# Batch routing placed earlier and in pairs, a drain two steps shorter, and quantizers that convert to 8 bit integers

## The chip, the core and the metric

The kernel runs on one core of a Trainium2 chip. The metric is the device time of one execution in microseconds (us). Before the change three runs took 914.68, 917.12 and 919.01 us, with a median of 917.12 us. The engines named below are PE (TensorE, matrix products), DVE (VectorE), ACT (ScalarE), POOL (GpSimd) and the DMA queues that SP (SyncE) and POOL issue into.

## The reference

The input x has 64 batches of 64 tokens with 128 features, so 4096 tokens. Four residual layers follow each other, each on a layer norm of x:

```
x = x + attention0(norm(x), ctx, mask)   # 16 heads of 64, scores + mask, softmax, output product
x = x + ffn0(norm(x))                    # layer norm with gain, then two quantized products
x = x + attention1(norm(x), ctx)         # 16 heads of 8, biases on q, k, v, o
x = x + ffn1(norm(x))                    # 8 experts, the best 2 of each token
```

The quantized product of ffn0 rounds its activations and its weights:

```
amax = max(quantile(abs(x), 0.995), 1e-5)
s = 127 / amax
q = clip(round(x * s), -128, 127) / s        # activations, a quantile over the whole tensor
# weights: clip(round(w / gamma), -1, 1) * gamma with gamma = mean(abs(w)) + 1e-5
h = gelu(quant(h) @ quant_w(w1).T);  out = quant(h) @ quant_w(w2).T
```

The expert layer of ffn1 picks two experts for each token:

```
logits = x @ router_w;  top_vals, top_idx = top_k(logits, 2);  importance = softmax(top_vals)
for each chosen expert e: y = (silu(x @ w1[e]) * (x @ w3[e])) @ w2[e]
out = sum of importance * y
```

## The kernel before

Tokens lie in 32 tiles of 128. Each engine runs its own program, written out by hand in program order, and waits on semaphores of the others; an engine never overtakes a waiting instruction of its own. So what an engine issues behind a waiting instruction waits too. The program has five stages.

**Attention 0** runs over the 32 tiles. **The quantized layer** then searches a quantile, runs the first product (`first_product`, eight groups of 512 tokens), searches a second quantile and runs the second product (`second_product`, again eight groups). In the first product ACT makes the integers of a group in two passes: `scale0` (L699) multiplies by the scale and adds 1.5 * 2^23, which rounds, and `whole0` (L704) takes that number off again and writes bf16. DVE clips them (L1204), PE transposes them and multiplies, ACT applies gelu (L708) and DVE keeps the eight largest values of each stretch with MAX8 (L1216). In the second product ACT scales four chunks of 512 (L747); then ACT brings two of them to bf16 (L755) and DVE clips those (L1238), while DVE brings the other two to bf16 (L1235) and clips them (L1241). PE multiplies (L1683), and DVE adds the result to x (L1246) and takes the statistics of four tiles (L866).

**Attention 1** runs in steps (`step1` on PE, ACT and DVE, `heads1` on POOL). Step t works on several tiles at once: scores and softmax of tile t, transposed probabilities of tile t-1 (PE L1528, ACT L790), their product with v for tile t-2 (PE L1730), the output product of tile t-3 (PE L1737 and L1761), the addition to x for tile t-4 (DVE L1265), its statistics, the norm of tile t-5 (DVE L1295), its transpose for the router (PE L1757) and, one step on, its logits (PE L1749). The exponential of tile t is ACT L819. POOL makes per step the normalised x of a later tile (L540, L542), the masked keys (L511) and one reciprocal root (L550). For tiles from `NARROW` on, the keys are masked in halves and the scores take two rounds.

**Routing** is done in batches of 8 tiles (`BATCH`), hung into these steps. For batch b: ACT copies its logits; `choose(b, 0)` and `choose(b, 1)` on DVE (6 instructions each) find the best and the second best expert; `choose(b, 2)` counts tokens per expert along the batch; PE forms running ranks (`rank`, L1696 to L1698); ACT copies them; `place(b)` on DVE (9 instructions, L1355 to L1363) gives each token row its slot. `tables` on DVE (18 instructions in three parts) then tells which expert each block of 128 slots belongs to, once for the batches 0 and 1 (phase 0) and once for 2 and 3 (phase 1). POOL scatters each token's row to its two slots in DRAM: 64 indirect DMAs (L581), as many per step as `ROW_STEPS` says.

**The expert stage** loops over 40 pairs of blocks, 20 per phase. SP loads a pair's rows (L408); a phase's first load waits for all 32 scatters of the phase and its table. PE transposes them (L1774), ACT and DVE split them in a high and a low part (L834, L1400), PE multiplies (L1790 to L1792), ACT applies silu (L843, its first call loads a table), DVE multiplies the gate (L1420), PE transposes and multiplies again (L1802, L1813), DVE scales the result (L1430), and POOL scatters it back to DRAM with two indirect DMAs per pair (L599). At the end SP loads the two parts of every token and DVE adds them.

The steps of attention 1 before `DRAIN` (35) run ahead of this loop; the later ones, up to 39, are taken into it, two per pair. The order of POOL is: the steps with their scatters, the scatters of batch 2, the results of the pairs 0 and 1, the 16 scatters of batch 3 (which wait for `place(3)`), and then the results of the pairs 2 to 39.

## Time and profile before

The table gives the profiled execution: 916.61 us, with 914.8 us from its first to its last instruction.

| what | value |
|---|---|
| device time of the profiled execution | 916.61 us |
| span in the profile | 914.8 us |
| median of three runs | 917.12 us |
| PE busy | 755.2 us, 83% |
| DVE busy | 661.9 us, 72% |
| ACT busy | 497.0 us, 54% |
| POOL busy | 462.5 us, 51% |
| chain that ended last, by engine | PE 63%, DVE 15%, ACT 9%, issue 7% |
| mean granted TensorE clock | 0.892 |

Busy shares are means over all stages, and each stage has another limit, so they say little on a change in one stage. The chain is followed back from the last instruction to what released it; "issue" in it is time in which an engine waited for nothing that the profile shows. A row of a timeline gives the start and the duration of one instruction or of several of a kind, and in brackets how long the engine had been idle before it and who released it.

### The profile page before, as it was taken

What the parts mean: (1) busy time and instruction counts of PE and PEld (TensorE: products, weight loads), DVE (VectorE), ACT (ScalarE), POOL (GpSimd) and SP (SyncE); (2) the same over time, 40 slices, a digit from 0 to 9 for tenths busy, and PEclk for the clock granted to TensorE, in tenths of its full rate; (3) what the DMA queues carried; (4) which work ended last, traced back from release to release, by engine and by line L of the source; (5) the groups of instructions that cost most, each with busy time, mean ns of one, the idle gap of its engine ahead of it and who ended that gap; (6) DMA issues with size and microseconds to landing.
All of it is one profiled execution on the core that took longest, in us unless ns stands there. A gap on an engine that the chain in (4) does not pass through costs nothing.

```text
span 914.8 us, 18684 instructions
## 1 busy us (share of the span) xinstructions
PE 755.2 (83%) x5895; PEld 562.0 (61%) x5895; DVE 661.9 (72%) x1677; ACT 497.0 (54%) x946; POOL 462.5 (51%) x526
## 2 busy tenths in 40 slices
PE   5699999999999999943577457999989778999980
PEld 5567777777777777631234344666767556777760
DVE  2867777777777777877698696888996836655572
ACT  2555555555555555420783586888775535444430
POOL 0434455554445554530000128997597584777771
PEclk9999999999999999975787656999995759999995
DMA  9722222322222210020000201000000032332355
GB/s 232 163 63 63 64 65 64 81 71 65 62 62 62 62 33 4 2 93 0 1 1 1 93 0 47 2 1 2 8 25 25 28 88 56 94 91 78 89 159 161
DMA packets 77303, 53.98 MB, mean 59 GB/s; under 512 B 10508, under 2 KB 73231, under 8 KB 76848
## 3 DMA queue, kind: packets, MB, share of 16 engines
q1 hardware_dynamic: 72624, 44.54, 19.4%
q0 software_dynamic: 4608, 8.54, 2.8%
q8 instruction: 39, 0.64, 0.3%
q14 instruction: 32, 0.26, 0.1%
HBM read 23.50 MB, written 30.59 MB: 59 GB/s over the span
## 4 chain that ended last, share of the span: by engine, by line
PE 63%; DVE 15%; ACT 9%; issue 7%; DMA 3%; POOL 2%; SPq 0%; DVEq 0%; ACTq 0%; POOLq 0%
PE ps L1541 6%; PE ps L1500 6%; PE ps L1528 6%; PE ps L1486 5%; PE ps L1487 3%; PE ps L1813 3%; PE ps L1488 3%; PE ps L1517 3%; PE ps L1518 3%; PE ps L1519 3%; PE ps L1790 2%; PE ps L1792 2%; PE ps L1791 2%; PE ps L1714 2%; PE ps L1454 2%
## 5 line engine op out<-in xcount | busy, mean ns | idle before, releaser
L483 POOL TENSOR_TENSOR sm<-sm,sinv 128x1024 f32<-128x1024 f32 x32 | 61.0, 1906 | 93.1 <-DVE sinv L1025 93.1
L511 POOL TENSOR_TENSOR cs<-h,hmask 128x1024 f32<-128x1024 f32 (+1 forms) x32 | 50.5, 1578 | 107.9 <-DVE col L1190 106.7
L948 DVE COPY ctxT<-ps 64x1024 f32<-64x1024 f32 x64 | 78.5, 1227 | 32.6 <-PE ps L1519 32.0
L636 ACT COPY wide<-ps 128x512 f32<-128x512 f32 x128 | 75.2, 588 | 48.9 <-PE ps L1488 44.2
L480 POOL TENSOR_TENSOR sm<-sm,smx 128x1024 f32<-128x1024 f32 x32 | 61.0, 1906 | 77.7 <-DVE smx L1002 77.7
L599 POOL DMA_INDIRECT parts<-m_raw x80 | 79.4, 993 | 30.9 <-issue 19.3
L643 ACT COPY ctxT<-ps 64x1024 f32<-64x1024 f32 x64 | 64.3, 1005 | 48.5 <-PE ps L1519 44.4
L1486 PE MATMUL ps<-x_high,split_a 128*128 (+1 forms) x256 | 82.0, 320 | 6.7 <-ACT xnT L630 5.0
L1528 PE MATMUL ps<-ident,sm 128*128 128x128 f32 x512 | 75.2, 295 | 5.0 <-POOL sm L483 2.7
L581 POOL DMA_INDIRECT rows<-wide,slot x64 | 63.9, 999 | 23.9 <-issue 17.6
L1487 PE MATMUL ps<-x_low,split_a 128*128 (+1 forms) x256 | 73.2, 286 | 0.0
L1488 PE MATMUL ps<-x_high,split_b 128*128 (+1 forms) x256 | 73.0, 285 | 0.0
L1541 PE MATMUL ps<-ctxT,pT 128*64 128x128 f32 x1024 | 71.0, 283 | 1.1 <-ACT pT L665 1.1
L1528 PEld LDWEIGHTS ps<-ident,sm 128*128 128x128 f32 x512 | 63.5, 152 | 9.0 <-ACT sm L819 5.2
L1541 PEld LDWEIGHTS ps<-ctxT,pT 128*64 128x64 f32 x1024 | 56.2, 139 | 10.0 <-ACT pT L665 2.2
L1500 PE MATMUL ps<-wide,xnT 128*64 128x512 f32 x256 | 62.0, 605 | 0.0
L1486 PEld LDWEIGHTS ps<-x_high,split_a 128*128 128x128 f32 x256 | 49.7, 194 | 19.8 <-ACT wide L636 8.3
L843 ACT ACTIVATE sm<-ps 128x512 f32<-128x512 f32 x40 | 23.9, 598 | 67.2 <-PE ps L1792 67.2
L1400 DVE TENSOR_TENSOR cl_ring<-ps,ch_ring 128x256 fp32r<-128x256 f32 x40 | 17.0, 424 | 57.7 <-ACT ch_ring L834 56.9
L998 DVE TENSOR_TENSOR sm<-ps,absb 128x512 f32<-128x512 f32 x64 | 41.2, 686 | 22.5 <-PE ps L1500 22.3
L1517 PE MATMUL ps<-split_cd,ch_ring 128*128 128x512 f32 x128 | 51.4, 402 | 0.8 <-ACT wide L636 0.8
L1269 DVE TENSOR_REDUCE smx<-ps 128x16 f32<-128x1024 f32 x32 | 39.1, 1221 | 17.6 <-PE ps L1714 17.1
(280 smaller groups left out, 2080.3 us busy)
## 6 DMA issues: line engine op xcount, KB each, us to landing
rows<-filler SPq DMA_DIRECT2D x28, 660.0 KB, 5.5
h<-rows SPq DMA_DIRECT2D x80, 66.0 KB, 1.9
cs<-parts SPq DMA_DIRECT2D x8, 512.0 KB, 4.6
ctxT<-in_ctxT SPq DMA_DIRECT2D x2, 1024.0 KB, 10.0
ctxT<-in_ctxT SPq DMA_DIRECT2D x1, 2048.0 KB, 7.7
ctxT<-in_we SPq DMA_DIRECT2D x2, 1024.0 KB, 6.6
out<-x_sb SPq DMA_DIRECT2D x8, 256.0 KB, 2.4
parts<-m_raw POOLq DMA_INDIRECT x80, 2.4
```

What stands on the lines that cost most here:

```text
L581: nc.gpsimd.indirect_dma_start(xs[:, :], bass.IndirectOffsetOnAxis(ap=slot[:, k, t:t + 1], axis=0), row[k][:, t, :], None, bounds_check=RO ...
L599: nc.gpsimd.indirect_dma_start(ybuf[:, :], bass.IndirectOffsetOnAxis(ap=at[:, D:D + 1].bitcast(i32), axis=0), at[:, 0:D], None, bounds_che ...
L636: nc.scalar.copy(u_sb[:, q // 2, h:h + 2, :].rearrange("p h k -> p (h k)"), u_bank(t, k)).then_inc(sem("u_ready"), 1)
L643: nc.scalar.copy(vp[64 * s:64 * s + 64, r, b, :], v_ps[64 * b:64 * b + 64, :]).then_inc(sem("v_act"), 1)
L948: nc.vector.tensor_copy(vp[64 * s:64 * s + 64, r, b, :], v_ps[64 * b:64 * b + 64, :]).then_inc(sem("v_dve"), 1)
L1486: mm(dst, mTh[:, h, :], ctxh[:, cols], start=True, stop=False)
L1487: mm(dst, mTh[:, h, :], ctxl[:, cols], start=False, stop=False)
L1488: ins = mm(dst, mTl[:, h, :], ctxh[:, cols], start=False, stop=True)
L1500: ins = mm(ps[64 * b:64 * b + 64, s, :], xnT[:, 64 * b:64 * b + 64], u_sb[:, q // 2, HALF * s:HALF * s + HALF, k:k + 64], start=True, stop ...
L1517: mm(dst, ch_ring[:, r, :], wc[:, heads], start=True, stop=False)
L1528: ins = nc.tensor.transpose(pT_ps[:, P * c:P * c + P], sm[:, r, P * c:P * c + P], ident[:, :])
L1541: ins = mm(o_ps[64 * b:64 * b + 64, 0:D], pT[:, c, 64 * b:64 * b + 64], vp[:, r, b, D * c:D * c + D], start=(c == 0), stop=(c == HALF - 1))
```

## The change

Five edits.

The quantizers write 8 bit integers. `scale0` scales and converts in one ACT instruction, and `whole0` is gone; DVE then only copies the integers to bf16 (a `tensor_copy` for each group of the first product). In the second product ACT scales and converts four chunks per group, and DVE copies the four to bf16; the two ACT passes and the six DVE clips are gone. The conversion itself rounds and saturates.

Routing moves forward and is put in pairs. The parts 0 and 1 of `choose` for the batches 0 and 1 come in one step (15 and 23), part 2 in the next, and `place` two steps after the first, where it came four steps after. `tables` of phase 0 moves from the steps 28 to 30 to the steps 26 to 28. `choose(2)` moves from step 30 to step 31, and `place(2)` from step 31 into pair 0 of the expert loop.

The scatters start at step 18 where they started at step 20: two per step to step 27, and three in each of the steps 28 to 31, so that the 32 of phase 0 end with step 31 as before. `NARROW` goes from 20 to 18.

`DRAIN` goes from 35 to 33: two more steps of attention 1 are taken into the expert loop. On POOL only the two reciprocal roots of the steps 33 and 34 stand before the first two scatters of batch 2, which now wait for `place(2)`.

Routing of batch 3 moves back by one pair in the expert loop.

```diff
-NARROW = 20
+NARROW = 18
-DRAIN = TILES + 3
-ROW_STEPS = {**{t: 2 for t in range(20, 29)}, 29: 3, 30: 5, 31: 6, 32: 3, 33: 3, 34: 3}
+DRAIN = TILES + 1
+ROW_STEPS = {**{t: 2 for t in range(18, 28)}, 28: 3, 29: 3, 30: 3, 31: 3}
-RANK_AT = {18: 0, 26: 1, 31: 2}
+RANK_AT = {17: 0, 25: 1, 33: 2}
...
+        q8 = absb[:, :, :].bitcast(i8)
...
-            tiles_deep(heads1, DRAIN, TILES + 4)
+            tiles_deep(heads1, DRAIN, TILES + 3)
+            rows_until(2 * 2 * BATCH + 2)
+            tiles_deep(heads1, TILES + 3, TILES + 4)
             rows_until(2 * 3 * BATCH)
...
-                nc.scalar.activation(absb[:, r, 0:W], hs[:, ds(g * W, W)], ACT.Copy, bias=MAGIC, scale=col[:, 11:12]).then_inc(sem("q0_scaled"), 1)
-
-            def whole0(g, r):
-
-                act.wait_ge(sem("q0_scaled"), g + 1)
-                nc.scalar.activation(q16[:, r, :], absb[:, r, 0:W], ACT.Copy, bias=-MAGIC).then_inc(sem("q0_whole"), 1)
+                if has_group(g, -2):
+                    act.wait_ge(sem("q0_ready"), g - 1)
+                nc.scalar.activation(q8[:, r, 0:W], hs[:, ds(g * W, W)], ACT.Copy, scale=col[:, 11:12]).then_inc(sem("q0_scaled"), 1)
...
+                        nc.scalar.activation(q8[:, r, W * c:W * c + W], hid[:, c, ds(g * W, W)], ACT.Copy, scale=col[:, 20:21]).then_inc(sem("hid_scaled"), 1)
...
-                    dve.wait_ge(sem("q0_whole"), g + 2)
-                    nc.vector.tensor_scalar(q16[:, n, :], q16[:, n, :], QMAX, QMIN, ALU.min, ALU.max).then_inc(sem("q0_ready"), 1)
+                    dve.wait_ge(sem("q0_scaled"), g + 2)
+                    if has_group(g, -1):
+                        dve.wait_ge(sem("q0T_psum"), g)
+                    nc.vector.tensor_copy(q16[:, n, :], q8[:, n, 0:W]).then_inc(sem("q0_ready"), 1)
...
+                    for c in range(HC):
                         dve.wait_ge(sem("hid_scaled"), g * HC + c + 1)
+                        nc.vector.tensor_copy(q2[:, r, c, :], q8[:, r, W * c:W * c + W]).then_inc(sem("hq_ready"), 1)
...
                 for b in (0, 1):
-                    if 0 <= t - (BATCH * b + 15) < 3:
-                        choose(b, t - (BATCH * b + 15))
-                    if t == BATCH * b + 19:
+                    for part in {15: (0, 1), 16: (2,)}.get(t - BATCH * b, ()):
+                        choose(b, part)
+                    if t == BATCH * b + 17:
                         place(b)
-                if 28 <= t < 31:
-                    tables(0, t - 28)
-                if t == 30:
+                if 26 <= t < 29:
+                    tables(0, t - 26)
+                if t == 31:
                     for part in range(3):
                         choose(2, part)
-                if t == 31:
-                    place(2)
...
-                if p == 5:
-                    place(3)
+                if p in (0, 6):
+                    place(2 + p // 6)
```

What the engines are given, before and now. DVE from the end of step 15 of attention 1; L1330 to L1337 before and L1317 to L1324 now are `choose(0, 0)`, and L1265 (now L1254) is the first instruction of step 16. Before:

```order
L1295 TENSOR_SCALAR wide<-x_sb,absb 128x128
L1330 TENSOR_REDUCE absb<-absb 128x8
L1331 TENSOR_TENSOR absb<-absb 128x64
L1332 TENSOR_TENSOR absb<-absb,rconst 128x64
L1333 TENSOR_REDUCE absb<-absb 128x8
L1334 TENSOR_TENSOR absb<-absb 128x64
L1337 SCALAR_TENSOR_TENSOR absb<-absb 128x64
L1265 TENSOR_TENSOR x_sb<-x_sb,ps 128x128
```

Now:

```order
L1324 SCALAR_TENSOR_TENSOR absb<-absb 128x64
L1317 TENSOR_REDUCE absb<-absb 128x8
L1318 TENSOR_TENSOR absb<-absb 128x64
L1319 TENSOR_TENSOR absb<-absb,rconst 128x64
L1320 TENSOR_REDUCE absb<-absb 128x8
L1321 TENSOR_TENSOR absb<-absb 128x64
L1326 TENSOR_TENSOR absb<-absb 128x8
L1254 TENSOR_TENSOR x_sb<-x_sb,ps 128x128
```

The six instructions of `choose(0, 1)`, L1317 to L1326, now stand between the last of `choose(0, 0)` and the addition of step 16.

PE from the last output product before the expert stage (L1761, now L1748): the table load, the transpose of the first pair's rows (L1774, now L1761), the first products of pair 0 (L1790, now L1777). Before:

```order
L1761 MATMUL ps<-wT,wide 128x128
L1779 TENSOR_LOAD tab_e
L1779 ISA x4
L1774 MATMUL ps<-ident,h 128x128 x2
```

Now, from the first pair's last product (L1779) on:

```order
L1779 MATMUL ps<-split_cd,cl_ring 128x512
L1717 MATMUL ps<-wide,pT 64x2x9 x16
L1724 MATMUL ps<-ident,wide 128x128
L1736 MATMUL ps<-wr,absb 128x8
L1683 MATMUL ps<-absb,below 128x64
L1684 MATMUL ps<-absb,ones 128x64
L1685 MATMUL ps<-absb,ones 128x8
L1744 MATMUL ps<-ident,wide 128x128
L1748 MATMUL ps<-wT,wide 128x128
```

Step 33 of attention 1, with the ranks of batch 2 (L1683 to L1685), now stands behind the products of pair 0; before, the steps 33 and 34 both stood ahead of the first transpose.

POOL from step 32 on (L550, now L552, is a step's reciprocal root; L581, now L583, scatters rows; L599, now L603, scatters results). Before:

```order
L581 DMA rows<-wide,slot 35840x132 x6
L550 TENSOR_TENSOR absb<-absb,mhalf 128x1
L581 DMA rows<-wide,slot 35840x132 x3
L550 TENSOR_TENSOR absb<-absb,mhalf 128x1
L581 DMA rows<-wide,slot 35840x132 x7
L599 DMA parts<-m_raw 8192x128 x4
L581 DMA rows<-wide,slot 35840x132 x16
L599 DMA parts<-m_raw 8192x128 x76
```

Now:

```order
L583 DMA rows<-wide,slot 35840x132 x3
L552 TENSOR_TENSOR absb<-absb,mhalf 128x1 x3
L583 DMA rows<-wide,slot 35840x132 x2
L552 TENSOR_TENSOR absb<-absb,mhalf 128x1
L583 DMA rows<-wide,slot 35840x132 x14
L603 DMA parts<-m_raw 8192x128 x4
L583 DMA rows<-wide,slot 35840x132 x16
L603 DMA parts<-m_raw 8192x128 x76
```

All 16 scatters of batch 2 now stand behind `place(2)`, which is in pair 0 of the expert loop; nine of them ran in the steps 32 to 34 before.

## Rows read from the trace of the kernel before

**Rows 1.** Windows: length, busy us (instructions) of PE, PEld, DVE, ACT, POOL; clock; DMA.

```profile
657.60:686.80 29.20, 26.21 (x362) 19.86 (x363) 27.94 (x64) 22.34 (x61) 26.20 (x32) 0.94 0.08 25
686.80:707.30 20.50, 20.27 (x154) 15.90 (x156) 13.80 (x39) 10.51 (x29) 14.66 (x19) 0.50 0.06 21
720.90:748.20 27.30, 18.56 (x121) 15.93 (x122) 15.30 (x59) 8.93 (x27) 18.81 (x21) 0.50 0.21 61
777.00:890.00 113.00, 107.98 (x679) 87.91 (x678) 66.46 (x193) 48.66 (x99) 84.97 (x87) 1.00 0.36 102
```

**Rows 2.** Groups by form, first product (441 to 475.2 us): busy us, mean ns | idle before.

```profile
L1216 DVE MAX8 cs<-ps 128x8 f32<-128x128 f32 x120 | 24.8, 280 | 0.9 <-PE ps L1667 0.8
L704 ACT ACTIVATE q<-absb 128x512 bf16<-128x512 f32 x8 | 5.7, 714 | 0.0
L1204 DVE TENSOR_SCALAR q<-q 128x512 bf16<-128x512 bf16 x8 | 2.3, 290 | 3.6 <-ACT q L704 3.3 <-issue 0.3
```

**Rows 3.** Timeline of DVE in the second product: start us, us, instruction [idle before].

```profile
521.84 0.48 DVE L1241 TENSOR_SCALAR q<-q 128x512 bf16<-128x512 bf16 x2
...
528.01 0.76 DVE L1235 TENSOR_SCALAR q<-wide 128x512 bf16 x2 [0.19 <-issue]
528.69 0.49 DVE L1238 TENSOR_SCALAR q<-q 128x512 bf16<-128x512 bf16 x2
...
529.50 0.74 DVE L1246 SCALAR_TENSOR_TENSOR x_sb<-ps,col,x_sb 128x512 f32 x1
...
549.70 0.74 DVE L1246 SCALAR_TENSOR_TENSOR x_sb<-ps,col,x_sb 128x512 f32<-128x512 f32 x1
```

**Rows 4.** Timelines around `place(0)`, ACT, DVE and PE, steps 18 to 20.

```profile
645.85 1.05 ACT L819 ACTIVATE sm<-sm 128x1024 f32<-128x1024 f32 x1
650.70 1.05 ACT L819 ACTIVATE sm<-sm 128x1024 f32<-128x1024 f32 x1
657.63 1.05 ACT L819 ACTIVATE sm<-sm 128x1024 f32<-128x1024 f32 x1
...
652.40 0.29 DVE L1265 TENSOR_TENSOR x_sb<-x_sb,ps 128x128 f32<-128x128 f32 x1
...
652.83 0.45 PE L1737 MATMUL ps<-ident,wide 128*128 128x128 f32 x1 [1.33 <-DVE x_sb L1265]
```

**Rows 5.** Timeline of POOL, the start of two steps with two scatters each.

```profile
665.20 0.82 POOL L540 TENSOR_SCALAR xn<-x_sb,mean,rstd 128x128 f32<-128x128 f32 x1
...
670.56 0.80 POOL L540 TENSOR_SCALAR xn<-x_sb,mean,rstd 128x128 f32<-128x128 f32 x1
```

**Rows 6.** Timeline of DVE at `place(2)`, end of step 31.

```profile
730.15 0.23 DVE L1355 TENSOR_TENSOR absb<-absb,rconst 128x64 f32<-128x64 f32 x1 [1.52 <-ACT absb L777]
...
732.30 0.29 DVE L1265 TENSOR_TENSOR x_sb<-x_sb,ps 128x128 f32<-128x128 f32 x1
```

**Rows 7.** Timeline from step 33 to the first products of the expert stage.

```profile
736.95 1.90 PE L1730 MATMUL ps<-wide,pT 128*64 128x18 f32 x32 [1.11 <-issue]
...
739.00 5.92 SPq L408 DMA_DIRECT2D h<-rows  x6
...
740.98 0.45 PE L1737 MATMUL ps<-ident,wide 128*128 128x128 f32 x1 [0.47 <-DVE x_sb L1265]
...
743.17 0.69 PE L1774 MATMUL ps<-ident,h 128*128 128x128 f32 x2 [0.49 <-issue]
...
744.98 0.79 PE L1790 MATMUL ps<-split_cd,ch_ring 128*128 x1 [1.12 <-DVE cl_ring L1400]
...
748.91 1.28 ACT L843 ACT_TABLE_LOAD   x1
```

**Rows 8.** Timeline of POOL in the expert stage, three of its indirect DMAs.

```profile
775.30 0.97 POOL L581 DMA_INDIRECT rows<-wide,slot  x1 [6.24 <-DVE wide L1363]
...
795.76 0.97 POOL L599 DMA_INDIRECT parts<-m_raw  x1 [0.30 <-issue]
...
894.97 0.97 POOL L599 DMA_INDIRECT parts<-m_raw  x1 [0.30 <-issue]
```

More of the change, by code:

```diff
@@ L115, in build @@
 def build(nc, a, out):
[L116 removed]
+    fp32, f32r, bf16, i32, i8 = mybir.dt.float32, mybir.dt.float32r, mybir.dt.bfloat16, mybir.dt.int32, mybir.dt.int8
     ALU, ACT, AX = mybir.AluOpType, mybir.ActivationFunctionType, mybir.AxisListType
@@ L744, in second_product @@
                 if has_group(g):
+                    if has_group(g, -2):
+                        act.wait_ge(sem("hq_ready"), (g - 1) * HC)
                     for c in range(HC):
-                        nc.scalar.activation(hid[:, c, ds(g * W, W)], hid[:, c, ds(g * W, W)], ACT.Copy, bias=MAGIC,
-                                             scale=col[:, 20:21]).then_inc(sem("hid_scaled"), 1)
-                    if has_group(g, -2):
-                        act.wait_ge(sem("h2_psum"), g - 1)
-                    for c in range(HC // 2):
-                        act.wait_ge(sem("hid_scaled"), g * HC + c + 1)
-                        act.sem_inc(sem("hid_scaled_seen"), 1)
-                        nc.scalar.activation(q2[:, r, c, :], hid[:, c, ds(g * W, W)], ACT.Copy, bias=-MAGIC).then_inc(sem("hq_whole"), 1)
+                        nc.scalar.activation(q8[:, r, W * c:W * c + W], hid[:, c, ds(g * W, W)], ACT.Copy, scale=col[:, 20:21]).then_inc(sem("hid_scaled"), 1)
             groups_deep(act, second_product)
@@ L1431, in _ @@
                     ins.then_inc(sem("y_ready"), 1)
-                if p in (2, 3):
-                    for part in ((0, 1), (2,))[p - 2]:
+                if p in (3, 4):
+                    for part in ((0, 1), (2,))[p - 3]:
                         choose(3, part)
-                if 6 <= p < 9:
-                    tables(1, p - 6)
+                if 7 <= p < 10:
+                    tables(1, p - 7)
                 if p in PARTS_AT:
```

28 lines of the change are left out of this document (9 added, 19 removed).

## The prediction, made before the changed kernel ran

> **What bounds the kernel now.** I read the windows first, then the timelines of the engines that wait in them. In the expert stage PE is busy for 108.0 of 113.0 us at full clock, and POOL for 85.0 [rows 1] (the window 777 to 890): PE is the bound there and POOL is second. Attention 1 changes its bound on the way. From 657.6 to 686.8 us DVE is busy for 27.9 of 29.2 us, so every DVE instruction of the routing adds to the time. From 686.8 to 707.3 us the clock stands at 0.50, the lower of its two levels; PE is busy for 20.3 of 20.5 us and DVE only for 13.8, so 6.7 us of DVE's time went to waiting there. From 720.9 to 748.2 the clock is at 0.50 again [rows 1].
>
> The link from DVE's routing to the other engines is the addition L1265, first instruction of a DVE step. `place(0)` stands ahead of it; L1265 starts at 652.40, and PE, idle for 1.33 us, goes on with L1737 at 652.83 once it is done. PE keeps its order, so the transposes behind it, ACT's copy and the next exponential are late as well: from L819 at 650.70 to the next at 657.63 it takes 6.9 us, where the one before took 4.85 (645.85 to 650.70) [rows 4].
>
> In the second product DVE gives 1.49 us of a group (528.01 to 529.50) to six conversions and clips, ahead of the addition L1246 and the statistics [rows 3].
>
> POOL needs 5.36 us for a step with two scatters (665.20 to 670.56) [rows 5]. In the expert stage its indirect DMAs follow each other every 1.28 us (16 from 775.30 to 795.76). At 775.30 it had waited 6.24 us for `place(3)` on DVE, and its last starts at 894.97 [rows 8].
>
> **The change part by part.** Durations are those of one profiled execution of 916.61 us (span 914.8), which lies 0.5 below the median of 917.12; I add that at the end.
>
> *First quantizer.* ACT loses L704 (8 times 0.71), DVE gets a copy from 8 bits to bf16 for a clip of 0.29 [rows 2]. No row shows a copy from 1 byte. The nearest are the bf16 clip, 0.29 [rows 2]; the pass from 4 bytes to bf16, 0.34 from start to start (two from 528.01 to 528.69), 0.42 taken alone; and an instruction at the plain rate on the same 512 elements, 0.74 (L1246) [rows 3]. I take 0.42, since that pass also changes the size of the element. Of ACT's passes only the first group's stands on the path: 0.71 - 0.13, about 0.6 us is saved. In the other groups MAX8 alone fills 24.8 us of DVE [rows 2], so DVE decides and what ACT saves hides nothing: 8 copies by 0.13 are +1.0. Together **+0.4**; bounds -0.7 (copies at 0.29) and +3.4 (at 0.74).
>
> The Trainium skill, "Vector Engine (DVE) Microarchitecture Reference", section 5.1, makes two elements per cycle depend on one source with both ends in SBUF, and asks for 2-byte elements only for the faster mode of four. By it the copy takes two elements per cycle, as the 4-byte pass at 0.42 would, and the sum stays; no row here shows a 1-byte source.
>
> *Second quantizer.* ACT's two extra passes by group go, so that ACT runs ahead of DVE. On DVE four copies at 0.34 (1.36) stand for 1.49: -0.13 by group, seven times from the first group's end (522.3) to the last L1246 (549.70), which is -0.9. I add -0.3 for waits on ACT that go. **-1.2**; bounds -3.7 (0.25 each, as the clips in L1241's pair) and +10 (0.74 each).
>
> *Attention 1 up to the addition of tile 28 (L1265 at 732.30).* Two terms go against each other. Steps 18 and 19 now take the POOL step of 5.36 us where steps of 4.85 stood (645.85 to 650.70 [rows 4]): +1.0. The pair of `choose` parts in step 15 puts 12 small instructions ahead of one L1265; at 0.24 each (nine of `place(2)` in 2.15 [rows 6]) that is 2.9 us, of which 1.4 come a step earlier than now. Between 0 and 1.4 I take +0.5, since DVE had room in these steps: L1265 was not what PE waited for before `place(0)`. `place(0)` follows part 2 at once, so that DVE has caught up less: between 0 and 2.15, +0.5. At the other end `place(2)` leaves the stretch, 2.15 us (730.15 to 732.30) and the wait of 1.52 for ACT ahead of it [rows 6]: -3.7. The other routing of the batches 1 and 2 has the same instructions ahead of the same L1265, in other steps. Scatters of 3 in the steps 28 to 31 (1.28 each) are covered: POOL has no x to normalise and no keys there. **-1.7**, with the 6.7 us of slow clock kept as they are; bounds -8 and +7 (below).
>
> *From there to the end.* The exchange of drain and expert loop looks like 6 us: the first transpose stands at 743.17, and 6.2 us of it are the steps 33 and 34, from 736.95 [rows 7]. In the new order the scattered rows decide it. SP's first load stood at 739.00 [rows 7] behind six scatters of step 31; three are 3.8 less, 735.2. It lands in at most the 4.2 to 743.17; I take half: 737.2. (These times are those of now, with L1265 of tile 28 at 732.30; the -1.7 comes on top.) But the steps are not gone; they are in pair 0 and in series with it. Transpose, split and their waits take 1.8 (743.17 to 744.98), the six products of pair 0 at half clock about 2.7 (0.45 each, an estimate from L1737): 741.7. Step 33 takes 4.0 (736.95 to 740.98) plus three rank products at the same 0.45: 747.0. Then ACT loads the silu table, 1.28 [rows 7], and eight small instructions follow in series (silu, both splits of pair 1, L1265, three of statistics, the norm), 2.3 by the 0.29 of L1265: 750.6. Step 34 goes on from L1265, at about 749.5, with what now takes 2.2 (740.98 to 743.17): pair 1 starts at 751.7. Now pair 1 also waits for the table that ACT loads at 748.91 [rows 7]. I count the start of pair 1 as unchanged: PE gains nothing.
>
> POOL loses instead. `place(2)` stands on DVE behind that norm: 750.6 + 2.15 = 752.8. POOL's 16 scatters of batch 2, nine of which now run in the steps 32 to 34, queue behind that wait, and then POOL has no gap: 16 x 1.28 and 0.8 for a reciprocal root, 774.1; four for the pairs 0 and 1, 779.2; 16 for batch 3, 799.7, if `place(3)`, a pair or some 3 us later than 775.30, is in time; 75 x 1.28 to the last start, 895.7, against 894.97. **+0.7**. What was slack of POOL is used up, and POOL is the next bound. `NARROW` and the later routing of batch 3 I cost at nothing: POOL's shorter keys are hidden by the loop of ACT and PE until scatters begin, and the four pairs that carry routing are only other pairs; if that cover goes, they cost what they shift `place(3)`.
>
> Sum: 916.61 + 0.4 - 1.2 - 1.7 + 0.7 = 914.8; with the 0.5 to the median **915.3 us**.
>
> **Rivals.**
>
> *The slow stretch goes (faster).* If `choose` and `place` of batch 1, done two steps earlier, no longer let the clock fall in attention 1, the 6.7 us of waiting at half clock [rows 1] do not come again: 908.7. For it: the fall at 686.8 lies between the routing parts of three successive steps. Against it: the same DVE instructions stand in fewer steps.
>
> *A second slow stretch (slower).* The pair of parts in step 23 keeps PE waiting on L1265 for about 3 us, part 2 and `place(1)` follow in the next two steps. If the clock falls there and again at the tables, a further 20 us at half clock cost another 6.7: 922.1. It decides from the second fall on; one is in the forecast. The rows show that the clock does fall amid such waits, and that PE then fills its time without getting faster.
>
> The Trainium skill, "TensorE: Matmul & The Clock Gate", section "Why this matters for your kernels", advises against pauses between bursts of products, as the array then goes back to half clock. The trace agrees (0.50 behind the routing); by that rule the pairs speak for this rival, with the same 922.1.
>
> *The 8 bit copy runs at the plain rate (slower).* At 0.74 the first quantizer costs 3.0 and the second 11.2 more than I took: 929.5. For it: no 1-byte row. Against it: 4-byte sources come every 0.34 here [rows 3].
>
> *The change does not do what it says.* The expert stage starts earlier and nothing comes of it, since POOL ends last: that is part of the forecast.
>
> **How the numbers follow.** Forecast 0.47 (its own range 911 to 920), no slow stretch 0.29, a second one 0.16, plain rate 0.08. A measurement here can tell about 0.5%, 4.6 us, from no change: 912.5 and 921.7. Faster: most of 0.29 and a tenth of the forecast, 0.31. Slower: 0.08 and most of 0.16, 0.22. Within: 0.47. The range of 8 in 10 reaches from beyond the fast rival to beyond the slow one and leaves the plain rate out: 907 to 924.
>
> **What would show it.** The copies from 8 bits at 0.4 us or 0.7 us; L1246 of the last group about 1 us earlier against the first scaling. L819 of tile 20 about 2 us later than now, the addition of tile 28 about 2 us earlier. The first transpose of the expert stage about 6 us before the steps 33 and 34 are done, and the products of pair 1 earlier only by what attention 1 gave. POOL without a wait on DVE from `place(2)` to the last few pairs. I am wrong if POOL still waits for L1430 over many pairs, if pair 1 comes over 3 us earlier than attention 1 explains, or if half clock in attention 1 is gone or twice as long.

## The result, and the profile after

The changed kernel took 921.3 us (median of 20 runs, 916.4 to 927.2) against 916.3 for the kernel before (20 runs); the ratio is 1.0056, 95% interval 1.0029 to 1.0083. It is slower by half a per cent, where the forecast was 915.3 and no change. The profiled execution of the changed kernel has a span of 920.0 us, 5.2 over the 914.8 of the one before, so the two profiles show the whole difference.

First the page of the changed kernel: its engines, and the granted clock in 40 slices of 23 us, with attention 1 in the slices from 552 us on.

```profile
PE 758.2 (82%) x5909; PEld 563.9 (61%) x5911; DVE 661.7 (72%) x1661; ACT 486.6 (53%) x922; POOL 459.9 (50%) x526
PEclk9999999999999999965797657999775769999995
```

Three rows of the timelines cut the span at the same places: the first exponential of attention 1 before (L819) and after (L810), and after, the addition of tile 28 (L1254, which was L1265 [rows 6]). The last scatter stands further down.

```profile
558.37 1.06 ACT L819 ACTIVATE sm<-sm 128x1024 f32<-128x1024 f32 x1
556.66 1.06 ACT L810 ACTIVATE sm<-sm 128x1024 f32<-128x1024 f32 x1
735.84 0.28 DVE L1254 TENSOR_TENSOR x_sb<-x_sb,ps 128x128 f32<-128x128 f32 x1
```

| stretch | before | after | change | forecast |
|---|---|---|---|---|
| start to first exponential | 558.37 | 556.66 | -1.7 | -0.8 |
| from there to the addition of tile 28 | 173.93 | 179.18 | **+5.2** | **-1.7** |
| from there to the last scatter | 162.67 | 163.84 | +1.2 | +0.7 |
| last scatter to the end | 19.83 | 20.32 | +0.5 | 0 |
| span | 914.8 | 920.0 | +5.2 | -1.8 |

Three of the four terms came out within 1 us. The second, attention 1, missed by 6.9. Its end came out as foreseen: from the exponential of tile 30 to that of tile 31 the changed kernel takes 7.1 us (727.02 to 734.11) for 11.4 (718.59 to 730.02), as `place(2)` is gone from there. Ahead of that, up to the exponential of tile 30, it had lost 10.1.

What happened there stands in the timelines of PE and DVE. The first group is the end of step 17 and the start of step 18 (columns as in [rows 4]); the second is step 23 and the start of 24; the last row is step 25.

```profile
640.95 1.11 PE L1717 MATMUL ps<-wide,pT 128*64 128x18 f32 x32
643.93 0.30 PE L1724 MATMUL ps<-ident,wide 128*128 128x128 f32 x1 [1.87 <-DVE x_sb L1254]
...
640.41 0.23 DVE L1342 TENSOR_TENSOR absb<-absb,rconst 128x64 f32<-128x64 f32 x1
643.50 0.29 DVE L1254 TENSOR_TENSOR x_sb<-x_sb,ps 128x128 f32<-128x128 f32 x1
...
675.84 1.11 PE L1717 MATMUL ps<-wide,pT 128*64 128x18 f32 x32
679.70 0.45 PE L1724 MATMUL ps<-ident,wide 128*128 128x128 f32 x1 [2.75 <-DVE x_sb L1254]
...
676.13 0.20 DVE L1317 TENSOR_REDUCE absb<-absb 128x8 f32<-128x64 f32 x1
679.27 0.28 DVE L1254 TENSOR_TENSOR x_sb<-x_sb,ps 128x128 f32<-128x128 f32 x1
...
692.47 0.22 DVE L1342 TENSOR_TENSOR absb<-absb,rconst 128x64 f32<-128x64 f32 x1 [2.68 <-ACT absb L763]
```

`place(0)` (L1342 and what follows) holds DVE for 3.1 us ahead of L1254, and PE pauses for 1.87 us; at the pair of `choose` parts (3.1 us from L1317 on) PE pauses for 2.75 us. The pause at `place(0)` was 1.33 [rows 4]. `place(0)` itself is no longer than it was (3.2 us, 649.17 to 652.40); but DVE comes to it 1.65 us before PE ends its last products, where it had been 2.32 us before. The start of `place(0)` and those products in the kernel before:

```profile
649.17 0.22 DVE L1355 TENSOR_TENSOR absb<-absb,rconst 128x64 f32<-128x64 f32 x1
...
650.38 1.11 PE L1730 MATMUL ps<-wide,pT 128*64 128x18 f32 x32
```

Behind each of the two pauses the clock is down. The windows, with the columns of [rows 1]:

```profile
644.40:654.60 10.20, 10.09 (x78) 8.02 (x76) 7.06 (x17) 5.28 (x13) 6.25 (x8) 0.50 0.05 16
654.60:678.50 23.90, 21.52 (x312) 15.33 (x311) 20.96 (x46) 19.69 (x55) 20.01 (x26) 1.00 0.08 24
678.50:709.20 30.70, 29.15 (x224) 22.54 (x224) 22.05 (x66) 15.14 (x42) 20.63 (x26) 0.50 0.06 19
777.00:890.00 113.00, 108.33 (x681) 88.12 (x680) 67.74 (x201) 49.58 (x102) 86.18 (x89) 1.00 0.37 100
```

In the half clock windows PE is busy to 95% and more and is the bound. From the first to the last exponential the clock is at half for 58 us, where it was 42 before. The expert stage is as it was [rows 1].

At the end POOL is the bound, as foretold. After `place(2)` it starts a scatter every 1.28 us until the last one; its waits from 756 to 905 us (us in all, times, longest), before and after:

```profile
756.05 1.03 POOL L583 DMA_INDIRECT rows<-wide,slot  x1 [2.42 <-DVE wide L1350]
899.68 0.97 POOL L603 DMA_INDIRECT parts<-m_raw  x1 [0.30 <-issue]
...
POOL rows L581 <- DVE wide L1363: 6.2, 1, 6.2
POOL parts L599 <- DVE m_raw L1430: 8.5, 9, 3.0
...
POOL rows L583 <- DVE wide L1350: 2.4, 1, 2.4
POOL parts L603 <- DVE m_raw L1417: 0.3, 1, 0.3
```

The 6.2 and 8.5 us for which POOL waited for DVE before (L581, L599) were its slack [rows 8]; after (L583, L603), once `place(2)` is done, no wait is longer than the 0.3 us that lies between any two of its DMAs.

The runs of one kernel spread: of the 20 of the changed kernel the shortest span, 914.6, had a mean granted clock of 0.898, the longest, 925.4, one of 0.877, and the others lie along a line between. Half clock time, worked out as twice the share missing from 1, costs 0.26 us of span per us on that line; on the same line through the runs of the kernel before beside the experiments it costs 0.32 to 0.37. So each kernel below is given with its ratio and the median clock of its runs (0.887 for the changed kernel). Each ratio is against runs of the kernel before taken beside it. Runs more than 1.5% above the fastest of their kernel are left out of the ratios; of the kernel before these were 6 to 9 of the 23 to 29 beside each experiment, at 925 to 928 us.

### The profile page after: what moved, and what is told of

It reads as the page before. It is cut to its first block, busy times and chain, and to the rows that moved or that the text cites. A ratio compares the mean times of both kernels' runs of the same rounds, so it can differ in the third digit from the quotient of the medians.

```text
span 920.0 us, 18646 instructions
## 1 busy us (share of the span) xinstructions
PE 758.2 (82%) x5909; PEld 563.9 (61%) x5911; DVE 661.7 (72%) x1661; ACT 486.6 (53%) x922; POOL 459.9 (50%) x526
## 4 chain that ended last, share of the span: by engine, by line
PE 60%; DVE 15%; issue 8%; ACT 6%; POOL 5%; DMA 4%; SPq 1%; DVEq 0%; ACTq 0%; POOLq 0%
PE ps L1528 6%; PE ps L1487 6%; PE ps L1515 6%; PE ps L1473 5%; PE ps L1474 3%; PE ps L1475 3%; PE ps L1504 3%; PE ps L1505 3%; PE ps L1506 3%; DVE cs L1209 3%; PE ps L1800 2%; PE ps L1701 2%; PE ps L1777 2%; DMA parts<-m_raw 2%; PE ps L1441 2%
## 5 line engine op out<-in xcount | busy, mean ns | idle before, releaser
L603 POOL DMA_INDIRECT parts<-m_raw x80 | 79.1, 989 | 24.4 <-issue 18.0
L583 POOL DMA_INDIRECT rows<-wide,slot x64 | 63.9, 999 | 20.2 <-issue 16.9
L834 ACT ACTIVATE sm<-ps 128x512 f32<-128x512 f32 x40 | 23.9, 598 | 65.5 <-PE ps L1779 65.5
```

Source lines behind the costliest of these rows:

```text
L583: nc.gpsimd.indirect_dma_start(xs[:, :], bass.IndirectOffsetOnAxis(ap=slot[:, k, t:t + 1], axis=0), row[k][:, t, :], None, bounds_check=RO ...
L603: nc.gpsimd.indirect_dma_start(ybuf[:, :], bass.IndirectOffsetOnAxis(ap=at[:, D:D + 1].bitcast(i32), axis=0), at[:, 0:D], None, bounds_che ...
```

## Experiments: the quantizers alone

`e1_quant`: the kernel before with the changed quantizers only.

> The kernel before with the two 8 bit quantizers alone. In the changed kernel the first scaling of attention 1 came 1.6 us early. Theory (the quantizers gain what they gained there, the loss is made later): 1.6 us less than before, ratio 0.998, half clock in attention 1 as before. Rival 1 (the shift moves the clock's falls, and the rhythm of attention 1 costs more when it starts earlier): 3 us or more over before, ratio 1.003 or more. Rival 2 (nothing of it arrives, PE waits elsewhere): 1.000.

Measured: 914.99 us, ratio 1.0026 (0.9998 to 1.0054), clock 0.891. The copies cost what was estimated (lines of the changed kernel by form: busy us, mean ns):

```profile
L1230 DVE CAST q<-absb 128x512 bf16<-128x512 int8 x32 | 14.6, 520 | 1.5 <-ACT absb L746 1.2
L1197 DVE CAST q<-absb 128x512 bf16<-128x512 int8 x8 | 3.4, 426 | 1.4 <-ACT absb L705 1.0 <-issue 0.4
...
527.23 1.43 DVE L1230 CAST q<-absb 128x512 bf16<-128x512 int8 x4
```

One copy takes 0.43 us and four in a row 1.43 (1.9 in two groups; the mean of 0.52 also holds one copy of 2.1). The plain rate of 0.74 is out. Yet in this kernel's own profile the first exponential stands at 558.69, not earlier than before: the 1.7 us of the changed profile are not a sure gain. The theory's 0.998 lies outside the interval. Rival 1 (1.003) and rival 2 (1.000) both lie in it and cannot be told apart by run time; what rival 1 gave as its reason, an earlier start of attention 1, is not in this profile. The quantizers neither won nor lost what could be measured.

## Experiments: the drain

`e4_drain` has the quantizers and the shorter drain on the old routing; `e2_old01` is the changed kernel with batches 0 and 1 in the old steps; `e3_old2` with batch 2 in the old steps; `e8_nodrain` with the old drain. With the drain goes the routing of batch 3, which comes one pair later in `e4_drain` than in the kernel before and one pair earlier in `e8_nodrain` than in the changed one. The diffs from here on show only the lines that decide, some of them drawn together; `...` stands for the rest.

```diff
# e4_drain, against before: besides the quantizers
-DRAIN = TILES + 3
+DRAIN = TILES + 1
...
# e2_old01, against after
-for part in {15: (0, 1), 16: (2,)}.get(t - BATCH * b, ()):
+for part in {15: (0,), 16: (1,), 17: (2,)}.get(t - BATCH * b, ()):
-    if t == BATCH * b + 17:
+    if t == BATCH * b + 19:
...
# e3_old2, against after
-RANK_AT = {17: 0, 25: 1, 33: 2}
+RANK_AT = {17: 0, 25: 1, 31: 2}
+if t == 31: place(2)
...
# e8_nodrain, against after
-DRAIN = TILES + 1
+DRAIN = TILES + 3
+if t == 33: place(2)
...
```

> The kernel before with the quantizers and the drain of one step less, all routing of the batches 0 to 2 and NARROW as before. Theory (the exchange of drain and expert loop gives PE nothing or a little): the quantizers' 1.6 us and 0 to 2 more, 913 to 914.7, ratio 0.996 to 0.998. Rival 1 (the drain in the expert loop costs by itself): 918 or more, 1.002. Rival 2 (the drain gives its 6 us whole): 909, 0.992.

> The changed kernel with batches 0 and 1 routed in the old steps (parts one by one in 15 to 17 and 23 to 25, place in 19 and 27, tables from 28, scatters from 20). Theory (the loss is in attention 1: the pairs and the earlier place let the clock fall earlier and for longer): half clock behind place(0) about 3 us instead of 10, the last exponential 5 to 6 us earlier than in the changed kernel, last scatter earlier by the same, about 914.5 us, ratio 0.998. Rival 1 (the loss is POOL's queue behind place(2) in pair 0, wherever attention 1 ends): 920, 1.004. Rival 2 (the slow stretch has nothing to do with where the routing stands): the last exponential where the changed kernel has it, 921, 1.005.

> The changed kernel with batch 2 routed as before (chosen in step 30, rank, top exponential and place in step 31, nine rows in the steps 32 to 34), so that POOL has its rows some 17 us earlier. Theory: attention 1 stays as long as in the changed kernel, and a little longer by place(2) (2 to 3 us); what POOL gains at the start does not help, since PE is then the bound and 2 to 5 us late: 918 to 920, ratio 1.002 to 1.004, with gaps on POOL in the last pairs. Rival 1 (place(2) in pair 0 is what costs, POOL being the bound): 915, 0.998.

> The changed kernel with the drain of before: steps 33 and 34 ahead of the expert loop, place(2) in step 33, batch 3 one pair earlier again. Theory (steps 33 and 34 on PE cover the wait for the scattered rows, and place(2) behind the products of pair 0 makes POOL the bound): place(2) some 10 us earlier, gaps on POOL in the last pairs, PE sets the end: 918, ratio 1.002 to 1.003. Rival 1 (the shorter drain does give PE its steps back): 922, 1.007. Rival 2 (the loss is attention 1 alone): 921, 1.0055.

| kernel | ratio | interval | clock |
|---|---|---|---|
| `e4_drain` | 1.0061 | 1.0030 to 1.0091 | 0.891 |
| `e2_old01` | 1.0069 | 1.0038 to 1.0101 | 0.890 |
| `e3_old2` | 1.0102 | 1.0070 to 1.0134 | 0.885 |
| `e8_nodrain` | 1.0091 | 1.0069 to 1.0114 | 0.884 |

`e3_old2` had 4 runs only. My theory missed four times; in `e4_drain` and `e8_nodrain` the first rival held, and in `e2_old01` too: 920 us, and POOL's scatters follow each other without a gap from `place(2)` to the last at 903.13. `e4_drain` and `e1_quant` have the same clock and differ in the drain and the later batch 3. Their intervals overlap, so the cost of the drain rests on the traces more than on the run times; PE's timeline at the start of the expert stage tells why. First `e1_quant`, then `e4_drain`:

```profile
733.84 1.11 PE L1717 MATMUL ps<-wide,pT 128*64 128x18 f32 x32 [1.11 <-issue]
739.09 0.69 PE L1761 MATMUL ps<-ident,h 128*128 128x128 f32 x2 [0.61 <-DMA h<-rows]
747.88 0.79 PE L1777 MATMUL ps<-split_cd,ch_ring 128*128 x1 [2.12 <-DVE cl_ring L1387]
...
732.47 0.64 PE L1750 MATMUL ps<-wT,wide 128*128 128x128 f32 x2
739.34 0.69 PE L1763 MATMUL ps<-ident,h 128*128 128x128 f32 x2 [6.23 <-DMA h<-rows]
751.67 0.77 PE L1779 MATMUL ps<-split_cd,ch_ring 128*128 x1
```

The first transpose of the stage waits for the scattered rows and comes at the same time in both, 739.1 and 739.3. With the old drain the steps 33 and 34 fill that wait; with the new one PE is idle for 6.23 us, and the steps follow behind, in series with pair 0: pair 1 starts 3.8 us later. A step that is moved out of a wait for something else is not saved, it is added. `e2_old01` has the late scatters too, and the same wait, 6.03 us. With the new routing the rows are there earlier and the exchange turns round. The first products of pair 1 in the kernel before, then in the changed one the first transpose and those products:

```profile
751.78 0.79 PE L1790 MATMUL ps<-split_cd,ch_ring 128*128 x1 [2.48 <-DVE cl_ring L1400]
...
741.26 0.69 PE L1761 MATMUL ps<-ident,h 128*128 128x128 f32 x2 [1.88 <-DMA h<-rows]
753.66 0.77 PE L1777 MATMUL ps<-split_cd,ch_ring 128*128 x1
```

The wait is 1.88 us, and pair 1 starts 1.9 us later than before where the addition of tile 28 was 3.5 later: the stretch between won 1.6, which I put down to the drain. In the profile of `e8_nodrain`, where the drain is undone and `place(2)` stands ahead of the loop, pair 1 starts 22.6 us behind the addition of tile 28 (736.37 to 758.92), against 17.8 in the changed kernel. So in the traces the parts of the change lean on each other. The run times do not show it: 1.0091 without the short drain (`e8_nodrain`) and 1.0061 with the short drain on late scatters (`e4_drain`) have intervals that overlap that of the changed kernel, 1.0056.

`e7_load` adds work to POOL alone.

```diff
+                if p == 4:
+                    for k in range(4):
+                        nc.gpsimd.memset(km[0][:, :, :], 0.0).then_inc(sem("vbd_set"), 1)
+                        pool.wait_ge(sem("vbd_set"), k + 4)
                 scatter_part(p)
```

> The changed kernel with 4 fills of 128x1024 on POOL (about 1 us each by the row of 128x576 in 0.58) between its scatters of the pairs 3 and 4, on a buffer that nobody reads any more. Theory (POOL has no gap from place(2) on and sets the end): all of it is added, last scatter and end 4 to 4.5 us later, ratio 1.010. Rival (PE or DVE sets the end): nothing added, 1.0056.

Measured: ratio 1.0102 (1.0048 to 1.0157), clock 0.885. Its timeline of POOL, the fills and the last scatter:

```profile
812.93 4.01 POOL L613 MEMSET cs<- 128x1024 f32 x4
...
909.67 0.97 POOL L603 DMA_INDIRECT parts<-m_raw  x1 [0.30 <-issue]
```

Ahead of the fills this run was already 5.6 us later than the changed kernel; its last scatter is 10.0 us later (909.67 to 899.68). The fills cost 4.4 us and nothing of it comes back. POOL sets the end of the changed kernel, as the forecast had it.

## Experiments: the routing of batches 0 and 1

`e5_r01` is the kernel with the quantizers and only the new steps of batches 0 and 1; `e9_b0old` the changed kernel with batch 0 in the old steps; `e10_place18` with `place` one step later.

```diff
# e5_r01, against e1_quant
+for part in {15: (0, 1), 16: (2,)}.get(t - BATCH * b, ()):
+    if t == BATCH * b + 17: place(b)
...
# e9_b0old, against after
+    if t == BATCH * b + (19, 17)[b]: place(b)
...
# e10_place18, against after
-    if t == BATCH * b + 17: place(b)
+    if t == BATCH * b + 18: place(b)
...
```

> The kernel before with the quantizers and only the routing of the batches 0 and 1 in the new steps (pairs in 15 and 23, part 2 in 16 and 24, place in 17 and 25, tables from 26, scatters from 18); drain and batch 2 as before. Theory (the new steps cost through the clock alone): more time at half clock than with the quantizers alone, by about 9 us as between the medians of the runs (207 in the changed kernel, 198 with the quantizers alone), and 0.27 us of time for each: 2.4 us over the quantizers alone, ratio 1.005. Rival 1 (the earlier scatters give more than the clock takes): 1.000. Rival 2 (the whole loss of 6.8 us that the profile shows up to the addition of tile 28 is these steps' own): 1.009.

> The changed kernel with batch 0 alone routed in the old steps (parts one by one in 15 to 17, place in 19, scatters from 20, four by step from 28); batch 1, drain and batch 2 as in the changed kernel. In nine profiles so far the time from the exponential of tile 15 to that of tile 20 was 25.6 to 26.6 us with batch 0 in the old steps and 29.9 to 38.9 us in the new ones. Theory (the routing of batch 0 in fewer steps is the largest part of the loss): 26 us there, and the end about 5 us earlier than in the changed kernel: 914.5 to 916, ratio 0.999 to 1.001. Rival 1 (the later scatters keep the first load of rows and place(2) as late as in the kernel with the old routing of both batches): ratio 1.005 or more. Rival 2 (the clock falls elsewhere instead): 1.0056.

> The changed kernel with place one step later (steps 18 and 26, tables from 27, scatters from 19). In the changed kernel place stands in the step of its own rank product, and DVE waits for the rank (2.68 us in step 25). Theory A (this wait is a large part of the pause on PE): 2 to 4 us less than the changed kernel, ratio 1.002 to 1.003. Theory B (it is the routing instructions themselves, wherever place stands within a step or two): 1.0056.

| kernel | ratio | interval | clock |
|---|---|---|---|
| `e5_r01` | 1.0070 | 1.0038 to 1.0102 | 0.884 |
| `e9_b0old` | 1.0047 | 1.0018 to 1.0077 | 0.888 |
| `e10_place18` | 1.0091 | 1.0060 to 1.0122 | 0.887 |

The new steps alone, without the drain, cost 0.44% over the quantizers alone (1.0070 to 1.0026), 4 us of the 6.9 by which the attention term missed, with the lowest clock of the three. Whether that is the clock's cost alone (the theory, 1.005) or the whole loss (rival 2, 1.009) the interval does not tell. `e10_place18` removed DVE's wait for the rank of its own step and did not get faster: that wait, which the prediction had not seen, is not the cause, and theory A falls. `e9_b0old` missed its theory too (0.999 to 1.001): from tile 15 to tile 20 it is as fast as was expected, in the table below, but what it wins there does not reach the end; both rivals, 1.005 and 1.0056, lie in its interval.

What the steps do to the time shows best from the exponential of tile 15 to that of tile 20, where only batch 0 is routed (starts in the timelines of ACT; half clock from the windows):

| kernel | batch 0 | tile 15 to 20, us | of it at half clock |
|---|---|---|---|
| before | old | 26.6 | 3.4 |
| `e1_quant` | old | 25.6 | 0 |
| `e2_old01` | old | 26.0 | 0 |
| `e4_drain` | old | 26.6 | 3.4 |
| `e9_b0old` | old | 26.1 | 2.9 |
| changed | new | 32.1 | 10.2 |
| `e3_old2` | new | 34.9 | 20.5 |
| `e5_r01` | new | 34.2 | 20.5 |
| `e7_load` | new | 35.6 | 20.5 |
| `e8_nodrain` | new | 29.9 | 6.8 |
| `e10_place18` | new, `place` in 18 | 28.5 | 3.4 |
| `e6_warm` (below) | new, products in the wrong steps | 38.9 | 23.9 |
| `e13_warm3` (below) | new, pauses filled | 33.2 | 17.1 |
| `e11_warm2` (below) | new, pauses filled | 28.4 | 0 |

No old one is above 26.6, no new one below 28.4. The direct cost, from the last row, is 2 to 3 us, about the +2.0 that the forecast added up for batch 0's steps; the rest goes with the clock: `e13_warm3` has the same steps and the same products as `e11_warm2` in this stretch, 17.1 us of half clock, and takes 4.8 us longer.

## Experiments: is it the pauses?

`e6_warm` and `e11_warm2` put idle products on PE (the identity by itself, into a bank that is overwritten next) ahead of the transpose L1724; `e13_warm3` fills all five pauses.

```diff
+                for _ in range({18: 7, 24: 10}.get(t, 0) if isinstance(t, int) else 0):   # e11; e6: 17: 14, 23: 20, 24: 8, 25: 12
+                    mm(pT_ps[:, 0:P], ident[:, :], ident[:, :], start=True, stop=True)
                 if has(t, -3):
                     pe.wait_ge(sem("on_ready"), t - 2)
```

> The changed kernel with idle products on PE ahead of the transpose that waits for DVE (14 in step 17, 20 in step 23, 8 in step 24, 12 in step 25; they write a bank that is overwritten next), so that PE does not pause while DVE routes. Theory (these pauses are what lets the clock fall): the half clock from 644 to 655 and most of that from 679 to 709 is gone, 25 us less of it, at 0.27 us each 6.7 us: 914.6, ratio 0.999. Rival 1 (the clock falls there anyway): the products delay the steps, 922 or more, 1.007. Rival 2 (the clock stays up, but PE then waits for DVE for the same time): 920, 1.0045.

Measured: ratio 1.0115 (1.0056 to 1.0175). The products stood in the wrong steps and were too long. They delay the rank product of their own step, and `place(0)` waits for that:

```profile
638.55 3.39 PE L1720 MATMUL ps<-ident 128*128 128x128 f32 x28
...
645.39 0.22 DVE L1342 TENSOR_TENSOR absb<-absb,rconst 128x64 f32<-128x64 f32 x1 [3.88 <-ACT absb L763]
```

A product of fp32 is two instructions (28 for 14), 0.24 us at full clock where I had sized it for one. The pause moved into the next step, and the clock fell there. Over its runs the clock is higher (0.899) and the time longer: products in the wrong place cost more than the clock gives back.

> The changed kernel with idle products (0.24 us each at full clock) where PE does pause: 7 in step 18 and 10 in step 24, ahead of the transpose that waits for DVE. Theory (the pause of 1.87 and that of 2.75 us are what lets the clock fall): half clock behind them gone, some 25 us less of it, at 0.27 each 6.7 us: ratio 0.999. Rival 1 (the clock falls there without a pause too): 1.0056 or more. Rival 2 (the clock stays up, PE waits instead): 1.004 with 25 us less of half clock.

Measured: 915.76 us, ratio 1.0003 (0.9981 to 1.0025), clock 0.899. Seventeen products that compute nothing take back the loss; the interval lies below that of the changed kernel (1.0029 to 1.0083), and the theory's 0.999 is in it. PE's timeline in step 18, the window that was at half clock in the changed kernel, then the next pause, in step 26, and the window behind it:

```profile
644.09 1.83 PE L1720 MATMUL ps<-ident 128*128 128x128 f32 x14
646.03 0.30 PE L1726 MATMUL ps<-ident,wide 128*128 128x128 f32 x1
...
644.20:656.90 12.70, 11.74 (x151) 9.13 (x152) 12.17 (x24) 8.65 (x23) 7.36 (x9) 1.00 0.04 13
...
692.93 0.30 PE L1726 MATMUL ps<-ident,wide 128*128 128x128 f32 x1 [1.83 <-DVE x_sb L1254]
...
694.30:711.40 17.10, 16.58 (x134) 12.38 (x133) 13.38 (x40) 9.33 (x23) 12.48 (x16) 0.50 0.06 18
```

`place(0)` holds DVE for 3.1 us here too (642.51 to 645.60), but PE does not stand still, and the clock stays at 1.00 but for 3.4 us (677.2 to 680.6) until the first pause that was left open. The Trainium skill, "TensorE: Matmul & The Clock Gate", section "Why this matters for your kernels", advises against long pauses between bursts of products. The two filled here, 1.87 and 2.75 us, are shorter than those that it names; filling them still won 5.6 us against the changed kernel.

> The changed kernel with idle products in all five pauses of PE behind step 17: 7 in step 18, 10 in 24, 8 in 26, 10 in 32 and 9 in 34. With those of the steps 18 and 24 alone the clock fell behind the next pause (1.83 us in step 26). Theory (each pause left open lets the clock fall again): half clock after 694 and around 730 shorter by some 20 us, 5 us less: 911 to 912, ratio 0.995. Rival 1 (the tables, the rows' landing and the silu table hold PE at half clock whatever is filled): only the fall behind step 26, 3 us, 0.998. Rival 2 (POOL or DVE sets the end and nothing comes of it): 1.000.

Measured: 917.61 us, ratio 0.9975 (0.9939 to 1.0011), clock 0.901. Not clearly more than with two pauses filled. In its profile the clock fell for 3.4 us behind a pause of 1.41 us in step 16, which I had not filled, and again from 648.6 on, behind no pause longer than 0.47 us:

```profile
631.24 0.30 PE L1726 MATMUL ps<-ident,wide 128*128 128x128 f32 x1 [1.41 <-DVE x_sb L1254]
...
648.60:669.10 20.50, 20.27 (x167) 15.86 (x167) 11.06 (x27) 10.72 (x28) 15.61 (x19) 0.50 0.07 21
```

`e12_pause` and `e16_twopause` set pauses where nothing is routed.

```diff
+                for _ in range(12 if t == 12 else 0):          # e16: t in (10, 12)
+                    link(nc.vector.tensor_tensor(rq, order, order, ALU.mult))
```

> The kernel before with the quantizers, and 12 idle instructions on DVE (0.22 to 0.24 us each, 2.9 us together, as many as the pair of choose parts has) at the end of step 12, where nothing is routed. Theory (a delay of DVE of that size costs its own length less some slack, 2.2 us, and then lets the clock fall for 10 to 20 us, another 3 to 5): 5 to 7 us over the quantizers alone, ratio 1.009. Rival (its own length alone, at full clock): 2.2 us over, 1.005.

Measured: ratio 1.0049 (1.0014 to 1.0084). The theory's 1.009 lies outside, the rival's 1.005 inside; that the kernel is 2.1 us over the quantizers alone is not sure, as the two intervals overlap. In the profile PE pauses as long as in step 23 of the changed kernel, and the clock is back after 3.4 us. The profiled execution took 911.75 us with a clock of 0.901; the clock of the runs is 0.890, about that of the quantizers alone (0.891).

```profile
617.79 0.44 PE L1726 MATMUL ps<-ident,wide 128*128 128x128 f32 x1 [2.75 <-DVE x_sb L1252]
...
617.80:621.20 3.40, 3.40 (x19) 3.17 (x23) 3.26 (x8) 1.60 (x4) 0.00 (x0) 0.50 0.02 5
```

> The quantizers alone, with 12 idle instructions on DVE at the end of step 12 and again of step 10. One such pause (2.75 us of PE) came back to full clock after 3.4 us and cost its own length, ratio 1.0049 against 1.0026 without. Theory (it takes pauses close behind each other for a long stretch of half clock): 10 us or more of half clock behind the second, 2 x 2.1 and 3 us or more: ratio 1.010 or more. Rival (two cost twice one): 1.0072, half clock 3.4 us behind each.

Measured: ratio 1.0028 (0.9987 to 1.0068), inconclusive: the interval is below both expectations, while its own median, 922.98 us, is 5.5 above that with one pause. The profiled execution took 937.5 us, and no reading rests on it. What makes a stretch long stays open.

## A kernel that beats both

The same products in other kernels: `e15_b0warm` (`e9_b0old` with 6 in step 20, 7 in 24, 5 in 26, 12 in 32, 10 in 34), `e14_e1warm` (`e1_quant` with 5 in 20, 4 in 24, 4 in 26, 7 in 28, 20 in 31, 6 in 32), `e17_beforewarm` (the same on the kernel before) and `e18_more` (`e14_e1warm` with 24 in 31, 8 in 32, 6 ahead of the first load's transpose, 5 ahead of pair 1).

> The kernel with batch 0 alone in the old steps and the rest of the change (ratio 1.0047), with idle products in its pauses: 6 in step 20, 7 in 24, 5 in 26, 12 in 32, 10 in 34. Theory: 25 to 30 us less of half clock, 7 us: 911 to 912, ratio 0.997. Rival (the pauses that are left, above all that for the rows at 731 to 736, let the clock fall anyway): 3 us, 1.001.

> The quantizers alone, with idle products in the pauses that PE has there: 5 in step 20, 4 in 24, 4 in 26, 7 in 28, 20 in 31 (a pause of 5.4 us behind choose and tables) and 6 in 32. Theory: half clock of the run shorter by 20 us or more, 5 to 6 us less than the quantizers alone: 910 to 911, ratio 0.997. Rival 1 (pauses of 0.9 to 1.8 us matter little one by one): only step 31, 2 us, 1.000. Rival 2 (the products make PE late): 1.003 or more.

> The kernel before, untouched but for idle products in its pauses: 5 in step 20, 4 in 24, 4 in 26, 7 in 28, 20 in 31 and 6 in 32, as in the kernel with the quantizers alone that came to 0.989. Theory (what was won there is the clock's, and the quantizers give at most 1 to 2 us): ratio 0.990 to 0.992. Rival (the two only work together): 0.996 or more.

> The quantizers and the idle products in those pauses, and in those still open: 24 in step 31, 8 in 32, 6 ahead of the first transpose of the expert loop (a pause of 2.4 us for the scattered rows) and 5 ahead of the products of pair 1 (2.5 us). Half clock left around 730 to 747 was 14 us. Theory (pauses of any cause let the clock fall): most of it gone, 3 us less than with the six steps alone: 905 to 906, ratio 0.985. Rival (the products delay pair 0 and pair 1 by what they win): 0.989.

| kernel | us | ratio | interval | clock |
|---|---|---|---|---|
| `e15_b0warm` | 918.39 | 1.0000 | 0.9960 to 1.0041 | 0.896 |
| `e14_e1warm` | 908.71 | 0.9888 | 0.9830 to 0.9947 | 0.911 |
| `e17_beforewarm` | 910.93 | 0.9966 | 0.9943 to 0.9989 | 0.907 |
| `e18_more` | 910.94 | 0.9972 | 0.9947 to 0.9998 | 0.911 |

`e14_e1warm` is the fastest, faster than the kernel before and than the changed one; it had 6 runs only, and `e17_beforewarm` and `e18_more`, with 12, put the gain at 0.3% rather than at 1.1. How large it is stays open between the two. Of the expectations, `e14_e1warm` came out below its theory (0.997), `e17_beforewarm` where its rival had it (0.996 or more), `e18_more` above both of its values (0.985 and 0.989), and `e15_b0warm` cannot tell its two apart. Filling more did not help. What PE waited for from 640 to 750 us (us in all, times, longest), and the window of attention 1's second half, for `e1_quant` and then for `e14_e1warm`:

```profile
PE ps L1724 <- DVE x_sb L1252: 12.5, 7, 5.4
640.00:730.20 90.20, 75.60 (x935) 58.78 (x936) 79.14 (x217) 61.17 (x168) 64.82 (x80) 0.85 0.07 23
...
PE ps L1726 <- DVE x_sb L1252: 2.9, 3, 1.4
640.00:730.20 90.20, 81.97 (x1053) 65.01 (x1050) 78.19 (x220) 63.16 (x173) 66.83 (x81) 0.96 0.08 25
```

Of 12.5 us that PE waited for DVE's addition, 9.6 are filled, and the clock goes from 0.85 to 0.96.

## Why the prediction was wrong, step by step

- **Quantizers, -0.8: within its range.** The copies took 0.43 alone and 0.36 in a row against the 0.42 and 0.34 taken. The profile shows -1.7, the run time of the part alone nothing, so that the profile's gain may be chance.
- **Attention 1, -1.7: this step failed; +5.2 was measured.** The term of -3.7 for `place(2)` came true (4.3 us from tile 30 to tile 31), and the small terms for `choose`, `place(0)` and the scatters, +2.0 together, were about right (2 to 3 us). The step said "with the 6.7 us of slow clock kept as they are", and they were not: 58 us at half clock for 42. The same routing in fewer steps makes PE's pauses longer, 1.87 us for 1.33 at `place(0)`, and filling this one and that of step 23 took back 5.6 us. By the two lines above, 0.26 to 0.37 us each, the 16 us more at half clock are an estimated 4 to 6 of the 6.9.
- **The rival of a second slow stretch** named that mechanism, at 922.1 us and a chance of 0.16; measured were 921.3. It put the falls at step 23 and at the tables; the trace has one at `place(0)` too. It reckoned with 20 us more at half clock, measured were 16, so that its time came so near is in part luck. What I had set against the fast rival, that "the same DVE instructions stand in fewer steps", was the argument for this one. Its price, 6.7 us for 20 us of half clock or 0.33, lies between what the runs of the changed kernel give (0.26) and those of the kernel before (0.32 to 0.37).
- **From tile 28 to the last scatter, +0.7: +1.2 measured.** The first transpose came 5.4 us after the addition of tile 28 (4.9 forecast), `place(2)` began 17.3 us after it (18.3), POOL had no gap from there, and `e7_load` shows that it sets the end. That PE gains nothing by the drain was off by 1.6 us, and hid a stronger dependence: with late scatters the exchange costs (`e4_drain`), with early ones it wins (`e8_nodrain`).
- **`NARROW` and the later batch 3**, which the prediction cost at nothing, were not tried alone; what they cost is not shown.

## What to carry to other kernels

When routing or other side work is moved into fewer steps, count not only its instructions but the longest pause that it leaves on PE: the pause is paid twice where the clock falls behind it. Idle products sized from the trace, put where PE waits and not ahead of what the other engine waits for, are a cheap trial of that; the clock of the stretch behind them tells whether they held it. Before a step is moved out of a wait, ask what the wait was for; if it is for something else, the step was free where it stood.

## What the runs showed of the hardware

- Pauses of PE of 1.87 and 2.75 us in the changed kernel were followed by 10.2 and 30.7 us at half clock, one of 1.83 us in `e11_warm2` by 17.1; one of 2.75 us by itself (`e12_pause`), one of 1.33 at `place(0)` before and one of 1.41 in `e13_warm3` by 3.4 us each, one of 1.41 in the changed kernel (at 631.6) by none. So the length of a pause does not settle it.
- Nor are long pauses the only thing ahead of a fall: in the profile of `e18_more`, as in that of `e13_warm3`, the clock fell (at 683.6) with none longer than 0.59 us since 640 us. Filling pauses made half clock rarer, it did not end it:

```profile
686.80:714.10 27.30, 26.91 (x234) 21.31 (x236) 16.44 (x47) 14.02 (x37) 15.69 (x19) 0.62 0.06 19
```

- The spread between runs of one kernel, 914.6 to 925.4 us of span in the changed one, goes with the mean granted clock, 0.898 to 0.877.
